# Extra matrix products, a third bank for the last sequence, an earlier table load and ranks from logits in a two-layer perceiver kernel

**Profile.** One profiled execution on the slowest core, in us unless ns is written; L12 is line 12 of the kernel. 1 busy time (PEld: TensorE's weight loads), 2 busy tenths in 40 slices (PEclk: granted clock), 3 DMA queues, 4 the chain that ended last, 5 costly groups with the idle time before them and its releaser, 6 DMA issues.

```text
span 298.4 us, 4925 instructions
## 1 busy us (share of the span) xinstructions
PE 251.0 (84%) x1886; PEld 178.7 (60%) x1886; DVE 189.3 (63%) x535; ACT 127.8 (43%) x274; POOL 42.1 (14%) x58
## 2 busy tenths in 40 slices
PE   8985766779758978899997799777496999999996
PEld 8553545546434466244494466345266799999995
DVE  5487888867456745989955637877738944614121
ACT  1455667831451014423303763765222574273331
POOL 4000000000200007646501000130304001000000
PEclk9998999965995899999999759997969799999999
DMA  7970000001990030000000000000000000000000
GB/s 216 296 263 3 3 1 2 2 2 34 417 393 2 3 141 2 0 0 0 0 2 2 2 0 2 1 2 1 2 1 0 0 2 0 2 1 18 2 0 18
DMA packets 5532, 13.74 MB, mean 46 GB/s; under 512 B 2177, under 2 KB 3585, under 8 KB 4866
## 3 DMA queue, kind: packets, MB, share of 16 engines
q1 hardware_dynamic: 4208, 10.73, 9.8%
q10 hardware_dynamic: 1298, 2.66, 2.7%
HBM read 13.13 MB, written 0.26 MB: 45 GB/s over the span
## 4 chain that ended last, share of the span: by engine, by line
PE 63%; DVE 20%; ACT 11%; issue 3%; POOL 2%; DVEq 0%; ACTq 0%; POOLq 0%
PE BK L2289 10%; PE BK L2274 9%; PE BK L2053 6%; PE BK L2157 3%; ACT WTF L742 3%; PE BK L2130 3%; PE BK L2247 3%; PE BK L2007 3%; PE BK L2141 2%; PE BK L1797 2%; DVE WTF L1323 2%; PE BK L2081 2%; PE BK L1776 2%; ACT WTF L812 1%; PE BK L1881 1%
## 5 line engine op out<-in xcount | busy, mean ns | idle before, releaser
L2274 PE MATMUL BK<-XT,WTF 128*128 128x256 f32 x128 | 32.0, 395 | 0.3 <-ACT WTF L897 0.3
L2289 PEld LDWEIGHTS BK<-WTF 128*128 128x128 f32 x256 | 30.9, 192 | 0.8
L2289 PE MATMUL BK<-WTF 128*128 128x128 f32 x256 | 31.0, 275 | 0.0
L897 ACT ACTIVATE WTF<-BK 128x512 f32<-128x512 f32 x32 | 18.8, 597 | 25.1 <-PE BK L2274 25.0
L2053 PE MATMUL BK<-XT,WTF 128*128 128x512 f32 x64 | 29.2, 596 | 0.3 <-DVE WTF L1378 0.2
L2274 PEld LDWEIGHTS BK<-XT,WTF 128*128 128x128 f32 x128 | 24.0, 198 | 3.7 <-ACT WTF L897 1.0
L1671 DVE SCALAR_TENSOR_TENSOR X<-BK,CW,X 128x128 f32<-128x128 f32 x32 | 9.7, 346 | 24.8 <-PE BK L2289 24.7
L742 ACT ACTIVATE WTF<-BK 128x512 f32<-128x512 f32 x40 | 22.3, 603 | 3.6 <-PE BK L1864 3.5
L587 POOL TENSOR_TENSOR RSTD<-VE,MHALF 128x2 f32<-128x2 f32 x8 | 5.4, 699 | 117.6 <-DVE VE L986 117.6
L1881 PE MATMUL BK<-WTF,KVW 128*32 128x160 f32 x256 | 13.2, 332 | 9.7 <-DVE WTF L1170 9.7
L1170 DVE TENSOR_SCALAR WTF<-WTF 128x512 f32<-128x512 f32 x40 | 16.7, 422 | 6.9 <-ACT WTF L742 6.5
(11 more groups left out here) (289 smaller groups left out, 480.3 us busy)
## 6 DMA issues: line engine op xcount, KB each, us to landing
WTF<-w_f_dram SPq DMA_DIRECT2D x2, 2048.0 KB, 15.4
WTF<-w_c_dram SPq DMA_DIRECT2D x1, 2048.0 KB, 7.7
decay<-c_decay_dram ACTq DMA_DIRECT2D x1, 1024.0 KB, 7.3
decay<-mask_q_dram SPq DMA_DIRECT2D x1, 1024.0 KB, 4.7
crows_sb<-c_rows_dram ACTq DMA_DIRECT2D x1, 544.0 KB, 8.2
w_e_sb<-w_e_dram SPq DMA_DIRECT2D x1, 480.0 KB, 3.9
w_b_sb<-w_b_dram SPq DMA_DIRECT2D x1, 384.0 KB, 5.1
WTF<-win_dram SPq DMA_DIRECT2D x1, 320.0 KB, 5.2
```

What stands on the lines that cost most here:

```text
L897: act.activation(GT[:, e % 2, 2 * p:2 * p + 2, lane_cols(h)], lane_bank(h, 2 + p).rearrange("p (a n) -> p a n", a=2), ACT.Gelu).then_inc(e ...
L2274: ins = pe.matmul(lane_bank(h, 2 + p)[:, 256 * i:256 * i + 256], w_f1[:, o:o + P], XT[:, lane_cols(h)], start=True, stop=True)
L2289: ins = pe.matmul(lane_bank(h, e % 2)[:, i * P:(i + 1) * P], GT[:, e % 2, j, b * P:(b + 1) * P], w, start=(j == 0), stop=(j == 3))
```

**Old kernel.**

| what | value |
|---|---|
| median of 3 runs | 302.23 us |
| the three runs | 302.23, 302.34, 295.51 us |
| the profiled execution's own time | 300.13 us |
| its span | 298.4 us |
| mean granted TensorE clock, 1.0 being 2.4 GHz | 0.914 |
| busy of the span: PE / DVE / ACT / POOL | 84% / 63% / 43% / 14% |
| the chain that ended last: PE / DVE / ACT | 63% / 20% / 11% |

**Reference program.**

```python
x = x + L0_xattn(ctx, ctx, ln(x))      # sampled cross attention, 16 heads x 5 samples
x = x + L0_attn(ln(x))                 # retention: (q k^T * decay) v, normed by head
x = x + L0_ffn(ln(x))                  # 8 gated experts, softmax router, best two
x = x + L1_xattn(ln(x), ctx, ctx)      # softmax attention, only the last keys are kept by the mask
x = x + L1_attn(ln(x))                 # 4-step linear attention over sequences, gated feed-forward
x = x + L1_ffn(ln(x))                  # 8 GELU experts, softmax router, best two
```

```python
gate_scores = softmax(gate_logits)
topk_val, topk_idx = top_k(gate_scores, 2)
topk_val = topk_val / (topk_val.sum(-1) + 1e-9)
```

**Modification.** Seven things are done, in the order of the program:

- B: `stay_warm(2, 5)`, five products of the identity, after the keys' and values' tail and ahead of the turned norm; ACT's one-element `Sqrt` stands right behind the copy of the normed input, ahead of the values' copy; `stay_warm(5, 10)`, ten products, after the values and ahead of the wait for the rotated keys.
- C: DVE writes the logits less their maximum into `PR` and finds the ranks from it. ACT's `Exp` reads `PR` and writes `EX`. The wait for it stands behind the ranks. The division of every chance by the sum is gone; in its place the sum times 1e-9 is added to the sum of the best two (`TOP`, a new tile of 128 x 4).
- D: `stay_warm(7, 10)` after the first four scores and ahead of `turn(0)`. `TBANKS` gives the last sequence's four units the banks 6, 4, 6 and 5. `turn(13)` and `turn(15)` wait for no copy, `turn(14)` for that of unit 12.
- E: `stay_warm` of 7, 3 and 4 products around the two turned norms ahead of `ff_up(0)`, and 20 products where there were 13 ahead of lane 0's last norm.

```diff
--- before.py
+++ after.py
@@ -342,6 +342,7 @@
         CMQ = after_sel([P, B, NE, NE])
         RK = sb("RK", [P, B, NE])
         S1 = sb("S1", [P, B])
+        TOP = sb("TOP", [P, B])
         CW = sb("CW", [P, B, NE])
         CW3 = R[:, :, :].rearrange("p g n -> p (g n)").bitcast(F32)[:, 0:B * 96].rearrange("p (b t e) -> p b t e", b=B, t=3)
         gate = sb("gate", [96, NE], BF16)
@@ -471,7 +472,8 @@
         lane_pair = lambda h: slice(2 * h, 2 * h + 2)
         SBANKS = (0, 1, 4, 5) * 2 + (4, 5, 2, 3) * 2
         score_bank = lambda n: bank(SBANKS[n])
-        turn_bank = lambda n: bank(6 + n % 2 if n < 8 else 6)
+        TBANKS = (6, 7) * 4 + (6, 6, 6, 6, 6, 4, 6, 5)
+        turn_bank = lambda n: bank(TBANKS[n])
         value_bank = lambda b: bank((2, 3, 7, 7)[b])
         DPROJ = (7, 8)
         OPROJ, FPROJ = (9, 11), (10, 12)
@@ -767,10 +769,11 @@
                     act.activation(wv_mid[:, :], BK[:, 4, 0:D], ACT.Copy).then_inc(b_v, 1)
                     tail()
                     norm_T(LN_B, 7)
+                    act.wait_ge(loads["cols"], 16)
+                    act.activation(RS[:, 0:1], col("eps"), ACT.Sqrt)
                     act.wait_ge(b_v_ps, 2)
                     act.activation(own(VZ), bank(4).rearrange("p (i j d) -> p i j d", i=16, j=4), ACT.Copy).then_inc(b_v, 1)
                     act.wait_ge(loads["decay"], 64)
-                    act.activation(RS[:, 0:1], col("eps"), ACT.Sqrt)
                     act.wait_ge(b_rot, 1)
                     for some in (slice(0, P), slice(P, TOK)):
                         for j in range(4):
@@ -785,7 +788,7 @@
                 if s == "C":
                     norm_T(LN_C, 7)
                     act.wait_ge(r_z, 1)
-                    act.activation(EX[:, :, :], EX[:, :, :], ACT.Exp).then_inc(r_exp, 1)
+                    act.activation(EX[:, :, :], PR[:, :, :], ACT.Exp).then_inc(r_exp, 1)
                     for e in range(NE):
                         if e == 1:
                             act.wait_ge(c_wide_ps, 1)
@@ -1338,11 +1341,8 @@
                     dve.wait_ge(r_lg_ps, 1)
                     lg = BK[:, 4, 0:B * NE].rearrange("p (b e) -> p b e", b=B)
                     settle(dve.tensor_reduce(S1[:, :], lg, AX.X, ALU.max))
-                    dve.tensor_tensor(EX[:, :, :], lg, over(S1[:, :], NE, 2), ALU.subtract).then_inc(r_z, 1)
-                    dve.wait_ge(r_exp, 1)
-                    settle(dve.tensor_reduce(S1[:, :], EX[:, :, :], AX.X, ALU.add))
-                    settle(dve.reciprocal(S1[:, :], S1[:, :]))
-                    settle(dve.tensor_tensor(PR[:, :, :], EX[:, :, :], over(S1[:, :], NE, 2), ALU.mult))
+                    dve.tensor_tensor(PR[:, :, :], lg, over(S1[:, :], NE, 2), ALU.subtract).then_inc(r_z, 1)
+                    dve.wait_ge(r_z, 1)
                     other, own = over(PR[:, :, :], NE, 2), over(PR[:, :, :], NE, 3)
                     dve.tensor_tensor(CMP[:, :, :, :], other, own, ALU.is_gt)
                     settle(dve.tensor_tensor(CMQ[:, :, :, :], other, own, ALU.is_equal))
@@ -1351,10 +1351,13 @@
                     settle(dve.tensor_tensor(CMQ[:, :, :, :], CMQ[:, :, :, :], over(before, B), ALU.mult))
                     settle(dve.tensor_tensor(CMP[:, :, :, :], CMP[:, :, :, :], CMQ[:, :, :, :], ALU.add))
                     settle(dve.tensor_reduce(RK[:, :, :], CMP[:, :, :, :], AX.X, ALU.add))
-                    settle(dve.scalar_tensor_tensor(out=PR[:, :, :], in0=RK[:, :, :], scalar=1.5, in1=PR[:, :, :],
+                    dve.wait_ge(r_exp, 1)
+                    dve.tensor_reduce(S1[:, :], EX[:, :, :], AX.X, ALU.add)
+                    settle(dve.scalar_tensor_tensor(out=PR[:, :, :], in0=RK[:, :, :], scalar=1.5, in1=EX[:, :, :],
                                                     op0=ALU.is_lt, op1=ALU.mult))
-                    settle(dve.tensor_reduce(S1[:, :], PR[:, :, :], AX.X, ALU.add))
-                    settle(dve.tensor_scalar(S1[:, :], S1[:, :], 1e-9, None, ALU.add))
+                    settle(dve.tensor_reduce(TOP[:, :], PR[:, :, :], AX.X, ALU.add))
+                    settle(dve.scalar_tensor_tensor(out=S1[:, :], in0=S1[:, :], scalar=1e-9, in1=TOP[:, :],
+                                                    op0=ALU.mult, op1=ALU.add))
                     settle(dve.reciprocal(S1[:, :], S1[:, :]))
                     dve.wait_ge(consts_ready, 4)
                     dve.tensor_tensor(CW3[:, :, :, 0:NE], over(PR[:, :, :], 3, 2),
@@ -1986,6 +1989,7 @@
                     pe.wait_ge(proj_ps, 2)
                     pe.matmul(BK[:, 4, 0:D], w_b[:, 4 * D:5 * D], centre, start=True, stop=True).then_inc(b_v_ps, 1)
                     tail()
+                    stay_warm(2, 5)
                     norm_T(LN_B, 7)
                     pe.wait_ge(ln_xT, xT_count(LN_B))
                     for j in range(4):
@@ -1996,6 +2000,7 @@
                         ins = pe.matmul(BK[:, 4, b * P:(b + 1) * P], XT[:, b * P:(b + 1) * P], wv_mid[:, :],
                                         start=True, stop=True)
                     ins.then_inc(b_v_ps, 1)
+                    stay_warm(5, 10)
                     pe.wait_ge(b_rot, 2)
 
                     def scores(b):
@@ -2133,9 +2138,9 @@
                     def turn(n):
                         b, g = n // 4, n % 4
                         pe.wait_ge(d_exp, n + 1)
-                        if n >= 8:
-                            pe.wait_ge(d_pT, n - 4)
-                        elif n >= 2:
+                        if n >= 8 and n not in (13, 15):
+                            pe.wait_ge(d_pT, 9 if n == 14 else n - 4)
+                        elif 2 <= n < 8:
                             pe.wait_ge(d_pT2 if n % 2 else d_pT, n // 2)
                         for h in range(4):
                             ins = pe.transpose(turn_bank(n)[:, h * P:(h + 1) * P], SS[:, b % 2, 4 * g + h, :], ident[:, :])
@@ -2294,6 +2299,7 @@
                         masks(n)
                     pe.wait_ge(d_q, 1)
                     scores(range(0, 4))
+                    stay_warm(7, 10)
                     turn(0)
                     turn(1)
                     masks(4)
@@ -2340,12 +2346,15 @@
                     project_keys(1)
                     turn_context(0)
                     project_context(0)
+                    stay_warm(3, 7)
                     lane_norm_T(LN_E, 1, 1)
+                    stay_warm(3, 3)
                     lane_norm_T(LN_E2, 0, 1)
+                    stay_warm(3, 4)
                     ff_up(0)
                     project_qkvg(1)
                     ff_down(0)
-                    stay_warm(3)
+                    stay_warm(3, 20)
                     lane_norm_T(LN_F, 0, 0)
                     logits(0)
                     pe.wait_ge(loads["w_f1"], 16)
```

**After the run.** The edit saved 3.0% of the run time.

The changed kernel takes 287.76 us, the median of 4 runs (286.96 to 288.14). The kernel before, run beside it, takes 300.35 us, the median of 4 (295.51 to 302.34). The ratio is 0.9695 with a 95% interval of 0.9626 to 0.9765, so it is faster. (The ratio leaves out the longest executions of the kernel before, which is why it is nearer to 1 than the two medians are.) The profiled execution takes 287.95 us with a span of 286.2, against 300.13 and 298.4: 12.2 us of span less.

What follows compares the result with a forecast made beforehand. TensorE, 84% busy, was taken to run at half clock after waits. 5.3 + 0.7 + 4.5 + 0.65 + 2.9 + 0.9 = 14.95 off 300.13 gave 285.2; part of the median's 2.1 made it 286.5 us, range 282 to 293.

Steps and rivals of the forecast that it cites:

- Table load, 1.3: Retention: ACT's square root table loaded earlier, behind the normed input's copy, lets the first scores start sooner; 1.3 us.
- Retention, 5.3 in all: Stage B: earlier table plus ten products at full clock end the last multiplication at 99.2 instead of 104.48; 5.3 us.
- the first rival: Retention and attention: the clock falls again after the products; 292 us, or 289 to 290 with one alone; chance 0.24.
- A clock of 0.50 in retention: Sign of being wrong: half clock between retention's first scores and last multiplication, which should follow 10.5 us behind the first.
- Router, 0.7: First router: DVE ready 1.3 us earlier, but TensorE's six expert products limit the gain to 0.7 us; low bound nothing.
- Attention's first half, 4.5: Ten products ahead of turn(0) keep the clock full, so the copy of unit 6 comes 4.5 us earlier; low bound 0.
- Third bank, 0.65: Attention's last sequence: with its own bank turn(15) starts when the exponentials end, and unit 15's copy 0.65 us earlier.
- Seam, 2.9 and 0.9: Lanes' seam: products in waits let ff_up(0) run at full clock, 2.9 us; the second up gains 0.9; low bounds 0.
- The median: Whole time: the sum's 285.2 lies 2.1 us under the median; somewhat more than half was carried over, giving 286.5.
- The clock falls again behind the products: Retention or attention: TensorE finishes sooner, waits more and loses the clock; 292 us for both; chance 0.24.
- The products do nothing: All places: no effect on the clock, only table, router and bank are left; 299.5 us; chance 0.09.
- The products stand in the way: At an already low clock the products delay TensorE's queue in retention, attention, seam and last norm; 309.7 us; chance 0.05.

Runs made afterwards that it cites:

- old_ranks: The changed kernel with the router's ranks found from the chances again, as in the kernel before; 288.96 us in its profiled execution.
- pool_after_router: The changed kernel with POOL's building of the masked keys moved behind the router's weights; 289.67 us in its profiled execution.
- no_products: The changed kernel without its added products, 13 instead of 20 ahead of lane 0's last norm; ratio to the kernel before 0.9904.
- attention_end_bridge: The changed kernel with 4, 3, 3 and 2 products ahead of turn(13), turn(14), turn(15) and values(3); 289.55 us in its profiled execution.
- double_attention: The changed kernel with 20 products instead of 10 ahead of turn(0); 290.38 us in its profiled execution.
- retention_bridge: The changed kernel with four more products between the first and second sequence's scores in retention; median 287.9 us, ratio 0.968.
- both_bridges: The changed kernel plus four products in retention, 3, 3, 3 and 2 at attention's end, five ahead of the wait for DVE's division; median 287.83 us.
- changed_again: The changed kernel run once more, unchanged; 292.72 us in its profiled execution.

**Why the prediction was right.**

It gave 286.5 us and faster; measured were 287.76 and faster. Its sum was 14.95 us against the profiled execution, where the two profiles differ by 12.2.

- **Table load, 1.3.** Measured 1.35 on the start of the first scores, 1.54 alone; the ten products took the other 0.2, where the sum had 0.1.
- **Retention, 5.3 in all.** This is the term that was mis-sized: 3.3. The step "at full clock one sequence follows the other by 2.66" assumed that the clock stays. It fell once, behind the second sequence's scores, as the first rival had it (price there 2.0; measured 1.9). A clock of 0.50 in retention was named as a sign of being wrong, and it was seen: from the first multiplication's start to the last one's end 12.5 us passed, not 10.5. With the clock full the term is right: 28.2 - 23.0 = 5.2 in old_ranks.
- **Router, 0.7.** Measured 0.28. The bound by TensorE was right (0.66 with POOL out of the way), and the reason for less was named and then set aside: "POOL has only one multiplication left by then". It had more than one: the comparisons started at 114.78, when two of the four were still to end. The rows of before held this already: four multiplications in 4.03 us from 115.46 put the third at 117.5 to 118.5, so 118.06 lies amid the third and not, as I wrote, the fourth.

The Trainium skill (SBUF — State Buffer, Who interferes with whom) says that a VectorE instruction with two SBUF inputs and a GpSimd one that reads SBUF block each other for a whole instruction. The traces agree: beside POOL's multiplications the comparisons took 0.71 and 1.26, without them 0.42 each (pool_after_router).

- **Attention's first half, 4.5.** Measured 4.74 between the two profiles, and in all nine profiles with the ten products it is 12.53 to 12.55. But the other side of the difference isn't fixed: the same code without products took 17.28, 13.51 twice and 12.53. The products take away 0, 1.0 or 4.7 us, by execution. I priced a stretch of one execution as if all had it. The term came out right because it was measured against the very profile that it was priced from.
- **Third bank, 0.65.** 0.23 between the profiles, since `turn(15)` was slow; with the clock full 24.53 - 23.98 = 0.55, in both with a low stretch 24.99 - 24.30 = 0.69. Right in size.
- **Seam, 2.9 and 0.9.** Measured 2.7 and 0.65; without products the seam took 15.69 to 16.33, with them 13.65 in all but one.
- **The median.** I carried over 1.3 of the 2.1 us by which the median of three lay above the profile. With 4 to 7 runs the median of the kernel before is 298.7 to 300.4 us, so it was the three that lay high. That the absolute forecast is within 1.3 us owes half to this, by luck: the sum was too large by 2.7, and the 1.3 added for a wrong reason took half of it back. Measured against 302.23 the fall would be 14.5, against the runs beside it 9 to 12.6.
- **The rivals.** "The clock falls again behind the products" came true in retention alone. "The products do nothing" fell: they carry about 6 of 9 us (no_products). "The products stand in the way" was seen in small: at low clock seven products took 2.71 us (attention_end_bridge), and twice as many are paid in full (double_attention).

What stays open: what decides in an execution whether a wait costs the clock. Retention's same code with the same waits kept it in one execution and lost it in others (old_ranks and the changed kernel). In these profiles that goes with when the clock last rose in stage A, 2.9 us ahead of its end or 0.9 to 1.2; why, no run shows. Nor is it known what makes the low stretch at attention's end long: old_ranks and retention_bridge, alike up to the end of retention, had the long one (11.41) and the short one (9.26).

**What to carry to other kernels.**

A product that nothing needs is worth its place if it fits wholly into a wait and the work behind the wait would else run at half clock; its price is known to 0.1 us (0.24 us a product of the identity at full clock), its worth only as a spread over executions. So compare stages by marks inside them, in several profiles, before a low stretch is priced, and compare two kernels by profiles that agree up to the place in question: one profile of the kernel before gave 4.7 us to a place that others give 0 or 1. And an edit that shortens a vector chain beside GpSimd has to be read against what GpSimd is doing in the new, earlier place.

**What the runs showed of the hardware.**

- In retention a clock of 1.00 was lost and kept with nearly the same work of TensorE: 2.56 and 2.55 us of the 3.40 from 88.7 to 92.1 (the changed kernel and old_ranks).
- Where the clock was held in one place, a low stretch stood in another: from 202.8 instead of 194.6 (attention_end_bridge), or in stage C from 117.6 instead of in retention (both_bridges beside changed_again). In retention_bridge it was held and none followed until 193.1.
- Stage A, the same in all kernels, ended between 75.5 and 81.1 us; these 5.6 us are nearly as much as the spread of the kernel before, 295 to 302 us. That they are its cause isn't shown, since only one of its executions was profiled.
- A low stretch at attention's end is short (3.4 us) or long (10 to 20 us); with the long one 11.4 to 11.6 us pass to the next mark instead of 9.25, 2.2 to 2.3 more.
